# First attention of a two-layer kernel: turning the minus-maxima into rows with VectorE block transposes

**Trace summary.** How to read it: one execution, slowest core, us unless ns; L and a number is a source line. 1 busy time by engine, 2 the same in 40 slices (tenths; PEclk the granted TensorE clock), 3 DMA queues, 4 the chain that set the end, 5 groups by cost and what they waited for, 6 DMA issues and landing times.

```text
span 653.4 us, 9996 instructions
## 1 busy us (share of the span) xinstructions
PE 647.6 (99%) x3480; PEld 495.7 (76%) x3480; DVE 414.1 (63%) x988; ACT 287.1 (44%) x558; POOL 243.3 (37%) x244
## 2 busy tenths in 40 slices
PE   8999999999999999999999999999999999999998
PEld 7887666666666666666888788888888888888886
DVE  6968777676777767771577564486655655646502
ACT  4333555455555555544345253264434444443321
POOL 4697333222333223321244548402234323323442
PEclk9999999999999999999999999999999999999999
DMA  9467344252232223030445501401011111012011
GB/s 308 144 180 156 97 124 124 59 144 82 80 78 50 80 80 79 18 114 18 122 160 181 179 17 37 128 1 34 32 34 47 51 33 34 32 33 80 10 56 65
DMA packets 24073, 55.17 MB, mean 84 GB/s; under 512 B 3892, under 2 KB 5144, under 8 KB 22968
## 3 DMA queue, kind: packets, MB, share of 16 engines
q1 hardware_dynamic: 23224, 54.21, 28.2%
q10 hardware_dynamic: 800, 0.33, 0.2%
HBM read 42.86 MB, written 11.54 MB: 83 GB/s over the span
## 4 chain that ended last, share of the span: by engine, by line
PE 95%; DMA 2%; DVE 1%; ACT 1%; POOL 0%; issue 0%; DVEq 0%; ACTq 0%
PE bank L52 26%; PE bank L53 25%; PE bank L54 25%; PE bank L1161 7%; PE bank L1192 6%; PE bank L1179 2%; PE bank L180 2%; DMA w_raw<-in_w_o 1%; PE bank L108 1%; PE bank L1168 1%; PE bank L344 1%; PE bank L1758 1%; DMA x<-in_x 0%; DVE down_w_lo L366 0%; DVE down_w_eff L353 0%; ACT down_w_hi L360 0%
## 5 line engine op out<-in xcount | busy, mean ns | idle before, releaser
L1105 DVE CUSTOM_DVE_ANT_0 bank<-bank,mask 128x512 f32<-128x512 f32 (+3 forms) x256 | 118.2, 523 | 42.5 <-PE bank L1161 42.3
L217 POOL TENSOR_TENSOR up_w_lo<-up_w_eff,up_w_hi 128x512 fp32r<-128x512 f32 x50 | 67.0, 1347 | 99.2 <-ACT up_w_hi L213 99.2
L382 POOL TENSOR_TENSOR down_h_lo<-hidden,down_h_hi 128x512 fp32r<-128x512 f32 x49 | 64.4, 1316 | 88.1 <-ACT down_h_hi L377 88.1
L52 PE MATMUL bank<-x0T_hi,up_w_hi 128*128 128x512 f32 x224 | 94.7, 423 | 0.0
L1057 ACT ACTIVATE probs<-bank 128x512 f32<-128x512 f32 x160 | 84.5, 597 | 22.3 <-PE bank L1179 22.3
L54 PE MATMUL bank<-x0T_lo,up_w_hi 128*128 128x512 f32 x224 | 88.5, 395 | 0.0
L53 PE MATMUL bank<-x0T_hi,up_w_lo 128*128 128x512 f32 x224 | 88.4, 395 | 0.0
L52 PE MATMUL bank<-down_w_hi,down_h_hi 128*128 128x512 f32 (+1 forms) x202 | 78.8, 390 | 0.4 <-POOL down_h_lo L382 0.4
L53 PE MATMUL bank<-down_w_hi,down_h_lo 128*128 128x512 f32 (+1 forms) x202 | 78.3, 388 | 0.0
L1008 POOL TENSOR_SCALAR_AFFINE_SELECT probs<-probs 128x512 f32<-128x512 f32 x64 | 40.0, 637 | 98.8 <-ACT probs L1057 98.8
L377 ACT ACTIVATE down_h_hi<-hidden 128x512 fp32r<-128x512 f32 x50 | 31.5, 631 | 89.7 <-PE bank L54 89.7
(11 more groups left out here) (176 smaller groups left out, 1391.9 us busy)
## 6 DMA issues: line engine op xcount, KB each, us to landing
w_raw<-in_w_gate_up SPq DMA_DIRECT2D x25, 512.0 KB, 3.5
w_raw<-in_w_down SPq DMA_DIRECT2D x25, 256.0 KB, 2.9
q_stack<-q_hi SPq DMA_DIRECT2D x32, 128.0 KB, 3.4
att<-att_T SPq DMA_DIRECT2D x16, 256.0 KB, 2.0
q_hi<-rope_hi SPq DMA_DIRECT2D x8, 256.0 KB
q_lo<-rope_lo SPq DMA_DIRECT2D x8, 256.0 KB
q_stack<-q_lo SPq DMA_DIRECT2D x16, 128.0 KB, 3.5
attention_or_xn<-att SPq DMA_DIRECT2D x16, 128.0 KB
```

What stands on the lines that cost most here:

```text
L52: pe.matmul(out, w_hi, m_hi, start=first, stop=False, skip_group_check=True)
L217: pool.tensor_tensor(self.half(self.w_lo[:, o % 2], k), self.half(self.w_eff, k), f32(self.half(self.w_hi[:, o % 2], k)), ALU.subtract).th ...
L382: pool.tensor_tensor(self.h_lo[:, k % 2, :], self.hid[:, o, b * S:(b + 1) * S], f32(self.h_hi[:, k % 2, :]), ALU.subtract).then_inc(self.h ...
L1105: dve.tensor_tensor_reduce(out=own, in0=own, in1=e.mask[:, S - w:S], scale=1.0, scalar=NEG, op0=ALU.add, op1=ALU.max, accum_out=rmax[:, i ...
```

**Timings so far.**

| | before |
|---|---|
| time, median of 3 runs | 654.97 us (654.96 to 655.46) |
| span of the profiled execution, first to last instruction | 653.4 us |
| TensorE matmul busy (PE) | 647.6 us, 99% |
| TensorE weight load busy (PEld) | 495.7 us, 76% |
| VectorE busy (DVE) | 414.1 us, 63% |
| ScalarE busy (ACT) | 287.1 us, 44% |
| GpSimd busy (POOL) | 243.3 us, 37% |
| granted TensorE clock, mean | 1.000 |

**Computes.**

```python
xn = _layernorm(x, axis=-1)
x = x + _L0_attn_ref(xn, w_qkv, w_o) + _L0_ffn_ref(xn, ...)

def _L0_attn_ref(x, w_qkv, w_o):
    ...                                   # q, k, v, rotary embedding
    keys = jnp.repeat(xk, N_REP, axis=1)  # N_REP = 4
    values = jnp.repeat(xv, N_REP, axis=1)
    scores = jnp.einsum('bhsd,bhtd->bhst', xq, keys) * scale
    scores = jnp.where(causal, scores, -jnp.inf)
    probs = jax.nn.softmax(scores, axis=-1)
    out = jnp.einsum('bhst,bhtd->bhsd', probs, values)
    ...
    return out @ w_o

def _L0_ffn_ref(x, ...):
    d = jax.nn.silu(linear(x, gate)) * linear(x, up)   # every weight times (su @ sv), elementwise
    return linear(d, down)
```

**Modification.** The minus-maxima of a half are written into a 128 x 32 tile whose other 24 columns are zeros, and VectorE turns it in four instructions, each a 32 x 32 block, into a 32 x 128 tile in SBUF; its first 8 rows are those that the DMAs read. TensorE's transposes, their places in the rings of banks, and ScalarE's copies are gone. VectorE waits for its own negation before the transposes, and before it overwrites the tiles it waits for the two row DMAs of the group before.

```diff
--- before.py
+++ after.py
@@ -827,7 +827,7 @@
 BLOCK_OF = {(j, i): sum(NJ - m for m in range(j)) + i - j for j, i in KEY_PIECES}
 FIRST_MAX_BURST, LAST_KEY_BURST = [(0, 6), (0, 0), (6, 11), (0, 0)], [(0, 5), (0, 0), (5, 10), (0, 0)]
 HIGH_AT, LOW_AT = 3, 0
-FIRST_ROW_AT, EARLY_GATE_AT = 14, 12
+EARLY_GATE_AT = 12
 BURSTS = 4 * (GROUPS + 1)
 
 
@@ -867,14 +867,14 @@
         pt = sb("probs", [P, KEYS, REP, P])
         att = sb("att_T", [P, 2, S])
         rmax = sb("row_max", [P, 2, 2, REP])
-        negm = sb("minus_max", [P, 2, 2, REP])
-        negrow = sb("minus_max_rows", [2 * REP, 2, P], F32R)
+        negm = sb("minus_max", [P, 2, 32], F32R)
+        negrow = sb("minus_max_rows", [32, 2, P])
         lrd_raw = e.hid[0:96, 10:13, :].rearrange("p o t -> p (o t)")[:, 0:CH0 * P + D]
         lrd_hi, lrd_lo = sem("lrd0_hi"), sem("lrd0_lo")
         ones = sem("k_ones")
         stk = [sem(f"stack_loaded{n}") for n in range(4)]
         s1_mm, reduced = sem("max_scores_mm"), sem("maxima")
-        neg_done, neg_mm, neg_copied = sem("minus_max_ready"), sem("minus_max_mm"), sem("minus_max_copied")
+        neg_zero, neg_done, neg_turned = sem("minus_max_zeros"), sem("minus_max_ready"), sem("minus_max_turned")
         neg_row = [sem(f"minus_max_row{i}") for i in range(NJ)]
         s2_mm, exp_done, masked, pv_mm, att_out = (sem("scores_mm"), sem("exp_done"), sem("masked"), sem("pv_mm"),
                                                    sem("att_out"))
@@ -899,10 +899,6 @@
         def key_ring(g, p):
 
             return wide if g == GROUPS - 1 and p in (1, 3, 4, 6, 8) else narrow
-
-        def row_ring(g, half):
-
-            return narrow if half or g == GROUPS - 1 else wide
 
         def stages_of(t):
 
@@ -928,10 +924,6 @@
                 if s["keys"] is not None:
                     for p in key_pieces(s["keys"], s["at"]):
                         key_ring(s["keys"], p).place(("keys", s["keys"], p), exp_done, KEYS * s["keys"] + p + 1)
-                if s["high"] is not None:
-                    row_ring(s["high"], 1).place(("minus_max", s["high"], 1), neg_copied, 2 * s["high"] + 1)
-                if s["low"] is not None:
-                    row_ring(s["low"], 0).place(("minus_max", s["low"], 0), neg_copied, 2 * s["low"] + 2)
 
         def load_stack(sp, g):
             b, kv = g // KV, g % KV
@@ -1028,25 +1020,14 @@
                             mask_keys(s["keys"], p)
 
         def scalar(act):
-            def minus_max_row(g, half):
+            def row_out(g, i):
 
                 r, slot = rows_of(g)
-                act.wait_ge(neg_mm, 2 * g + 2 - half)
-                if g >= 1:
-                    act.wait_ge(neg_row[2 * half], 16 * g)
-                    act.wait_ge(neg_row[2 * half + 1], 16 * g)
-                act.activation(negrow[:, half, :], row_ring(g, half).bank(("minus_max", g, half))[0:2 * REP, 0:P],
-                               ACT.Copy).then_inc(neg_copied, 1)
-                act.wait_ge(neg_copied, 2 * g + 2 - half)
+                act.wait_ge(neg_turned, 2 * g + 2 - i // 2)
                 if g >= 4:
                     act.wait_ge(s2_mm, KEYS * (g - 3))
-                row_out(g, 2 * half + 1)
-
-            def row_out(g, i):
-
-                r, slot = rows_of(g)
                 act.dma_start(f32(qst[r + STK - 1:r + STK, slot, :, i * P:(i + 1) * P]),
-                              f32(negrow[REP * (i % 2):REP * (i % 2 + 1), i // 2, :])).then_inc(neg_row[i], 16)
+                              negrow[REP * (i % 2):REP * (i % 2 + 1), i // 2, :]).then_inc(neg_row[i], 16)
 
             def exp_piece(g, p):
                 act.wait_ge(s2_mm, KEYS * g + p + 1)
@@ -1089,7 +1070,7 @@
                             exp_piece(s["keys"], p)
                     for half, g in ((0, s["low"]), (1, s["high"])):
                         if g is not None:
-                            minus_max_row(g, half)
+                            row_out(g, 2 * half + 1)
                             row_out(g, 2 * half)
 
         def vector(dve):
@@ -1108,10 +1089,23 @@
 
             def negate(g, half):
 
+                if g == 0 and half:
+                    dve.wait_ge(e.v_out, B)
+                    dve.memset(f32(negm[:, :, 2 * REP:]), 0.0).then_inc(neg_zero, 1)
                 dve.wait_ge(reduced, NJ * REP * g + (8 if half else 16))
                 if g >= 1:
-                    dve.wait_ge(neg_mm, 2 * g - half)
-                dve.tensor_scalar(negm[:, half], rmax[:, half], -1.0, None, ALU.mult).then_inc(neg_done, 1)
+                    dve.wait_ge(neg_turned, 2 * g - half)
+                    for i in range(2):
+                        dve.wait_ge(neg_row[2 * half + i], 16 * g)
+                dve.tensor_scalar(negm[:, half, 0:2 * REP], rmax[:, half].rearrange("p i h -> p (i h)"), -1.0, None,
+                                  ALU.mult).then_inc(neg_done, 1)
+                dve.wait_ge(neg_done, 2 * g + 2 - half)
+                if g == 0 and half:
+                    dve.wait_ge(neg_zero, 1)
+                for n in range(P // 32):
+                    own = slice(32 * n, 32 * (n + 1))
+                    last = dve.transpose(negrow[:, half, own], f32(negm[own, half, :]))
+                last.then_inc(neg_turned, 1)
 
             dve.wait_ge(e.mask_in, 16)
             for step in range(STEPS):
@@ -1162,12 +1156,6 @@
                                      start=(n == 0), stop=(n == nh - 1), skip_group_check=True)
                 last.then_inc(s1_mm, 1)
 
-            def minus_max(g, half):
-                pe.wait_ge(neg_done, 2 * g + 2 - half)
-                row_ring(g, half).free(pe, ("minus_max", g, half))
-                pe.transpose(row_ring(g, half).bank(("minus_max", g, half))[0:2 * REP, 0:P],
-                             negm[:, half].rearrange("p i h -> p (i h)"), e.ident[:, :]).then_inc(neg_mm, 1)
-
             def key_scores(g, p):
 
                 r, slot = rows_of(g)
@@ -1214,11 +1202,6 @@
                             max_scores(s["maxima"], maxima[n])
                         if n < len(keys):
                             key_scores(s["keys"], keys[n])
-                    for half, g in ((0, s["low"]), (1, s["high"])):
-                        if g is not None and (g, half) != (0, 1):
-                            minus_max(g, half)
-                if step == FIRST_ROW_AT:
-                    minus_max(0, 1)
 
         stage = Stage(sync, gpsimd, scalar, vector, tensor)
         stage.up, stage.load_stack, stage.key_ones, stage.att_stored = up, load_stack, key_ones, att_stored
```

**After the run.** Change in run time: +0.42%.

The changed kernel takes 657.94 us (median of 6 runs, 657.40 to 659.18) beside 654.97 us before. The ratio taken over all runs is 1.0042, with a 95% interval of 1.0026 to 1.0059 (that of the two medians is 1.0045): it is slower by 0.4%.

A forecast was written before the change was run, and what follows sets the result against it. The prediction took TensorE, busy for all of 120 to 200 us, as the bound. From 654.97 us it took 0.3 for the turns and gave back a few tenths for late maxima: 654.8 us, no change, range 652.5 to 657.8.

The forecast's parts named there:

- TensorE loses 32 turns of 273 ns, but its stream gets no shorter: TensorE, switch from 48-row to 128-row work: the removed turn was hidden there, counted 0.01 us each, 0.3 us in all.
- ScalarE's copy is off the bound: ScalarE: it loses a copy with each turn, but does not bound the kernel; no gain was counted.
- The bank rings: Rings of banks: the rows no longer take a turn in them, which only loosens them; no size given.
- Four transposes cost VectorE about 0.7 us a turn: VectorE, priced from the 171 ns negation: 22 us over 32 turns, busy share from 73% to about 82% between 60.9 and 294.0.
- The transposes stand behind the last maximum of a half: VectorE, before the next burst: idle time follows there, so most of the added transposes are absorbed.
- the term for the transposes: In the sum, time lost to late maxima behind VectorE's added work: a few tenths of a us given back.
- The strongest way to slower: Where burst and gating coincide, VectorE frees banks 0.1 us late, 32 times; TensorE waits 3 us: 658 us; slower 0.28.

**Why the prediction was wrong.**

The prediction was 654.8 us, no change; the kernel took 657.94 us, 0.4% more.

- *TensorE loses 32 turns of 273 ns, but its stream gets no shorter, since a turn hides in the switch from attention work on 48 rows to product work on 128 rows.* Right. From the last score matmul to the second product it is 0.66 us with the turn and 0.67 us without. With the harmful turns moved behind the combine, so that the rest of the change stood alone, the kernel took 654.62 us, 0.9997 of the time before (0.9988 to 1.0006).
- *ScalarE's copy is off the bound, its loss worth nothing.* Nearly. Without it the row DMAs, the tanh, the gating and a combine come earlier, and four times TensorE saves 0.11 to 0.13 us, about 0.5 us in all.
- *The bank rings, without the turns' places, only loosen, for no counted gain.* No gain from them was seen; by the rows, the small gain above came by way of ScalarE.
- *Four transposes cost VectorE about 0.7 us a turn, 22 us in all.* Too low: each takes 200 ns, 0.84 us a turn, and VectorE is busy for 28.6 us more. This did not decide the outcome: 112 such transposes without use, put into 28 of the 32 turns of the kernel before, kept VectorE busy for 23.4 us more and cost 1.55 us, 1.21 of them at one place.
- *The transposes stand behind the last maximum of a half, where idle time follows, and most are absorbed, with a few tenths given back.* This is the step that failed: the term for the transposes stood at about 0.1 us, and they cost 3.0 us. It had no row of its own: the timeline rows read for the prediction cover 201 to 213 us, less than one group, and the order of work repeats only every four groups: the weight chunks come every 16 steps, the groups every 12. In groups 3, 7, 11 and 15 the first half's turn is followed not by idle time but by the combine of the next weights, on which TensorE waits. There the transposes start it 0.75 us late, and TensorE loses 0.48 us to the bank that the combine still holds and 0.26 us to the masked probabilities, which GpSimd makes behind the low part of those weights. That is 4 x 0.74 = 3.0 us of loss, less the 0.5 us. With 0.1 us from the first group this makes 2.6 us; in the two traces, the stage from its first product matmul to its last is 2.60 us longer than before.
- *The strongest way to slower: VectorE, behind, frees a bank 0.1 us late at each of 32 turns, 658 us.* The kind of wait (a bank that VectorE frees late) was right for part of the loss. The count was not: it is four turns, at 0.48 us each, and a second wait, through GpSimd, was not foreseen. That the time came near 658 us is chance.

The main cause of the 0.4% is that in four of the 32 turns VectorE's transposes stand ahead of a weight combine on which TensorE then waits, directly and by way of GpSimd, 0.74 us each time. Two runs show it. With the four transposes of those four turns issued behind the combine, all else as changed, the loss was gone (654.62 us against 655.02 before). With four useless transposes put into those four turns of the kernel before, and nothing else changed, it took 659.13 us, 4.1 us more from 3.4 us of VectorE work. With the masks put ahead of the weights' low part on GpSimd, the changed kernel took 656.59 us: the second wait went and the first stayed.

What stays open: why one profiled execution of the kernel before waits 0.65 us in the down product near 360 us, where the traces of the five other kernels don't, and whether its other executions wait there too. Without that wait, what the stage's product matmuls take more than in the kernel before agrees with the difference of the median times within 0.4 us: 2.60 and 2.92 us for the changed kernel, -0.56 and -0.40 with the four turns behind the combine, 4.05 and 4.11 with transposes added to these four turns of the kernel before, 1.53 and 1.55 with them added to the other 28, 1.18 and 1.57 with the masks first. That speaks for a single odd execution and does not show it. Open too is whether the small gain of 0.5 us is all ScalarE's, as no run changed ScalarE's part alone.

**What to carry to other kernels.**

An engine's average idle share does not say that a small addition is absorbed: look at what that engine does next, behind every instance of the addition, over the whole period of the schedule (here 48 steps, the common period of the two loops), and not at one instance. An instruction that another engine's chain hangs on (here a combine that frees a bank and feeds two more engines) should come ahead of work whose result is needed later; moving four of 32 turns behind it was worth the whole 0.4%. And the busy time of an instruction on the bounding engine is not what its removal gives back: compare the starts of its neighbours at a place with it and one without.

**What the runs showed of the hardware.**

The turn on TensorE shows 273 ns and costs the stream nothing that could be measured here, because no weights for 128-row work are loaded for 0.37 us behind a burst of 48-row work, turn or not. With the turn, in the kernel before, the weights of the turn and of the first product start together behind that gap:

```profile
204.38 0.08 PEld L1168 LDWEIGHTS bank<-ident,minus_max 128*8 128x8 f32 x1 [0.37 <-issue]
...
204.38 0.19 PEld L52 LDWEIGHTS bank<-x0T_hi,up_w_hi 128*128 128x128 f32 x1
```

The Trainium skill, page "TensorEngine Tiling (Array Packing)", section "Key Properties", says that a change of the tiling mode drains TensorE. The 0.37 us gap in this trace agrees with that if 48-row and 128-row work run in different modes, which no row here tells.

The negation of 8 columns takes 0.17 us, but 0.45 to 0.68 us in seven places of the trace after, and at each of them it ends within 0.03 us of the end of a mask that GpSimd was running (at 229.22 + 0.46 = 229.68, where the mask ends at 229.01 + 0.64 = 229.65; at 233.84 + 0.68 = 234.52, where the masks end at 234.50). The same is seen before, at four places of 0.46 to 0.47 us. Four of the seven are the turns ahead of the combine, and the four before are the same turns, so this hold-up is no part of the difference. With the masks put ahead of the weights' low part, the negation met that low part on GpSimd instead and took 1.15 us, to 234.42, where the low part ends at 233.10 + 1.28 = 234.38:

```profile
233.10 1.28 POOL L217 TENSOR_TENSOR up_w_lo<-up_w_eff,up_w_hi 128x512 fp32r<-128x512 f32 x1
...
233.27 1.15 DVE L1103 TENSOR_SCALAR minus_max<-row_max 128x8 fp32r<-128x8 f32 x1
```

The Trainium skill, page "SBUF — State Buffer", section "SBUF: two separate sides", says that VectorE and GpSimd share a port pair: a VectorE instruction in a 2-port mode, or one with two SBUF inputs against a GpSimd instruction that reads SBUF, and a GpSimd instruction exclude each other, and the one that starts first holds the pair for its whole length. These rows agree for a negation that starts behind GpSimd's instruction; which mode the negation runs in, they do not tell. Not every VectorE instruction is held up: the block transposes kept their 199 to 204 ns throughout the trace after, also the four from 151.79 to 152.63 us, beside which a mask ran from 151.72 to 152.36.
